# Four-layer cross-attention: keys and values of two attentions projected earlier and kept in DRAM

**Profile.** How to read it: one execution, slowest core, us unless ns; L and a number is a source line. 1 busy time by engine, 2 the same in 40 slices (tenths; PEclk the granted TensorE clock), 3 DMA queues, 4 the chain that set the end, 5 groups by cost and what they waited for, 6 DMA issues and landing times.

```text
span 2023.5 us, 41622 instructions
## 1 busy us (share of the span) xinstructions
PE 1846.2 (91%) x13220; PEld 1613.4 (80%) x13220; DVE 1407.4 (70%) x3923; ACT 1305.9 (65%) x3606; POOL 651.7 (32%) x777
## 2 busy tenths in 40 slices
PE   4989888887889999979999997999999989999988
PEld 3766666665779999968999986889999869999977
DVE  3888898987366666666666667666666666666655
ACT  3988899998266666646666664366666556666642
POOL 2122243333133333423333331043333423333311
PEclk7999999999899999999999999999999999999999
DMA  5632334431110001000010000101000101001000
GB/s 147 161 83 70 82 86 124 116 99 39 45 37 22 21 21 41 21 22 22 22 41 21 21 27 10 51 22 40 24 21 21 43 1 43 22 21 41 6 1 22
DMA packets 74448, 89.97 MB, mean 44 GB/s; under 512 B 9265, under 2 KB 67265, under 8 KB 74306
## 3 DMA queue, kind: packets, MB, share of 16 engines
q1 hardware_dynamic: 74306, 88.21, 15.4%
HBM read 74.54 MB, written 13.63 MB: 44 GB/s over the span
## 4 chain that ended last, share of the span: by engine, by line
PE 61%; DVE 7%; ACT 4%; issue 1%; POOL 0%; ACTq 0%
PE PS L1459 17%; PE PS L1475 9%; PE PS L1488 9%; PE PS L1399 8%; PE PS L1373 8%; PE PS L1388 5%; PE PS L1564 2%; PE PS L1446 2%; DVE vr_lo L1901 1%; ACT vr_hi L1617 1%; DVE gb_lo L2019 1%; DVE gb_hi L2030 1%; PE PS L1493 0%; DVE kf L1847 0%; DVE nmaxb L1934 0%
## 5 line engine op out<-in xcount | busy, mean ns | idle before, releaser
L1638 ACT ACTIVATE shared<-PS,nmaxb 128x257 f32<-128x257 f32 x512 | 238.6, 473 | 79.9 <-DVE nmaxb L1934 79.8
L734 ACT ACTIVATE pr<-sm,nmax 128x256 f32<-128x256 f32 x512 | 253.6, 499 | 24.9 <-DVE nmax L1048 24.6
L1767 POOL TENSOR_TENSOR shared<-shared,rsb 128x512 f32<-128x512 f32 x256 | 267.2, 1044 | 0.0
L1765 POOL TENSOR_TENSOR p_key<-shared,rsb 128x2 f32 (+1 forms) x256 | 49.7, 194 | 628.0 <-DVE rsb L1939 628.0
L1625 ACT ACTIVATE pT_hi<-PS 128x512 fp32r<-128x512 f32 x256 | 153.2, 599 | 146.2 <-PE PS L1388 144.9
L1912 DVE TENSOR_TENSOR pT_lo<-PS,pT_hi 128x512 fp32r<-128x512 f32 x256 | 174.8, 683 | 21.8 <-ACT pT_hi L1625 21.8
L619 PE MATMUL PS<-ident,pr 128*128 128x128 f32 x1024 | 161.7, 282 | 24.8 <-ACT pr L734 13.1
L606 PE MATMUL PS<-k_pad,q_st 128*128 128x256 f32 x512 | 125.1, 327 | 55.7 <-DVE nmax L1048 36.1
L1934 DVE TENSOR_REDUCE nmaxb<-PS 128x2 f32<-128x514 f32 x256 | 174.7, 683 | 0.1
L1475 PE MATMUL PS<-pT_hi,vr_hi 128*128 128x256 f32 x512 | 156.0, 305 | 14.0 <-DVE vr_lo L1901 8.8
L1887 DVE SCALAR_TENSOR_TENSOR kT_lo<-PS,bc,kT_hi 128x256 fp32r<-128x256 f32 x256 | 112.1, 479 | 72.4 <-ACT kT_hi L1609 71.8
(11 more groups left out here) (255 smaller groups left out, 6074.4 us busy)
## 6 DMA issues: line engine op xcount, KB each, us to landing
scr<-qk SPq DMA_DIRECT2D x96, 128.0 KB, 2.4
q_st<-scr SPq DMA_DIRECT2D x96, 128.0 KB, 2.5
k_pad<-scr SPq DMA_DIRECT2D x128, 64.0 KB
stage_k<-in_wk SPq DMA_DIRECT2D x32, 256.0 KB, 3.5
stage_q<-in_wq SPq DMA_DIRECT2D x32, 256.0 KB, 4.1
stage_v<-in_wv SPq DMA_DIRECT2D x32, 256.0 KB, 4.3
stage_o<-in_wo SPq DMA_DIRECT2D x32, 256.0 KB, 2.7
k_pad<-scr SPq DMA_DIRECT2D x128, 32.0 KB
```

The lines of the kernel that those rows point to most:

```text
L734: e = nc.scalar.activation(pr[:, i % 4, qt * S:(qt + 1) * S], sm[:, i % 3, qt * S:(qt + 1) * S], ACT.Exp, bias=nmax[:, i % 4, qt:qt + 1], ...
L1638: e = nc.scalar.activation(pb[:, sl, qt, 0:S + 1], PS[:, 2 * (s % 2) + qt, 0:S + 1], ACT.Exp, bias=nmaxb[:, sl, qt:qt + 1], accum_out=sumb ...
L1767: nc.gpsimd.tensor_tensor(pb[:, sl, :, 0:S], pb[:, sl, :, 0:S], rsb[:, sl, :].unsqueeze(2).to_broadcast([P, 2, S]), ALU.mult).then_inc(nor ...
```

**Starting point.**

| | value |
|---|---|
| time, median of three | 2029.83 us |
| the profiled execution: time / span | 2025.28 us / 2023.5 us |
| granted TensorE clock, mean over the span | 0.974 |
| busy share PE / PEld / DVE / ACT / POOL | 91% / 80% / 70% / 65% / 32% |
| data moved | 89.97 MB, mean 44 GB/s |
| chain that ended last, PE's share | 61% |
| chain, largest lines | L1459 17%, L1475 9%, L1488 9%, L1399 8%, L1373 8%, L1388 5% |

**Task.**

```python
def _cross_attention(q_in, kv_in, wq, bq, wk, bk, wv, bv, wo, bo, bias_k, bias_v):
    # q_in (4, 256, 256) is the layer-normed x; kv_in is ctx; wq, wk, wv (256, 2048), wo (2048, 256)
    qh = (q_in @ wq + bq).reshape(b, q_len, H, K)      # H = 16, K = 128
    kh = (kv_in @ wk + bk).reshape(b, t, H, K)
    vh = (kv_in @ wv + bv).reshape(b, t, H, K)
    kh = concatenate([kh, bias_k]); vh = concatenate([vh, bias_v])   # one more key and value
    weights = softmax(einsum('bqhk,bthk->bhqt', qh, kh) / sqrt(K))
    return einsum('bhqt,bthk->bqhk', weights, vh).reshape(b, q_len, H * K) @ wo + bo

x = x + _cross_attention(layer_norm(x), xf_1, ...)     # first attention of the layer
x = x + _cross_attention(layer_norm(x), xf_2, ...)     # second attention
x = x + gelu(layer_norm(x) @ w_fc1 + b_fc1) @ w_fc2 + b_fc2
```

**Patch.** The keys and values of the first attention of each large layer are projected inside the small layers. There are 16 rounds (2 layers x 8 pairs), each of four key jobs and four value jobs, in all 128 side jobs `kv`, one in a step, from step 24 on, in steps that have no other side job, and never in every sixth step. GpSimd splits their weights. The key job leaves PSUM through ScalarE (with its bias), the value job through VectorE, both as plain float32, and a DMA stores each (256 KB) to DRAM (`k_raw`, `v_raw`). The split of the small MLP's weights moves from steps 227 and 246 to 250 and 244.

In the large layers the first attention (a == 0) has no `k` and `v` jobs. Two pairs of DMAs a head pair load the float32 keys and values back; ScalarE writes the high part and GpSimd the low part (`raw_hi`, `raw_lo`). The second attention (a == 1) keeps its table. What is left of the jobs of a pair in the first attention keeps its order and its steps.

```diff
+    KV_FROM, KV_STEPS = 24, []
+    for s in range(KV_FROM, U):
+        if s not in taken and (s - KV_FROM) % 6:
+            KV_STEPS.append(s)
+    KV = [(r, kind, i) for r in range(2 * PAIRS) for kind in "kv" for i in range(4)]
+    for i, s in enumerate(KV_STEPS):
+        side(s, "kv", i)
...
+            def kv_out(i):
+                r, kind, b = KV[i]
+                l, p = divmod(r, PAIRS)
+                sp.wait_ge(ring_free, JOB["kv", i] + 1)
+                if kind == "k":
+                    x, h = divmod(b, 2)
+                    sp.dma_start(k_raw[l, p, x, :, h * BANK:(h + 1) * BANK], kv_slot(i)).then_inc(kv_st[i % 4], 16)
+                else:
+                    sp.dma_start(v_raw[l, p, :, 2 * b:2 * b + 2, :],
+                                 kv_slot(i).rearrange("p (r n) -> p r n", r=2)).then_inc(kv_st[i % 4], 16)
...
+            def raw_job(i, ps):
+                r, kind, b = KV[i]
+                if b == 0:
+                    t.wait_ge(kvw_lo[kind], r + 1)
+                wh, wl = kvw[kind]
+                if kind == "k":
+                    x, h = divmod(b, 2)
+                    c, w = slice(h * BANK, (h + 1) * BANK), slice(x * BK, (x + 1) * BK)
+                    n = 0
+                    for dt in range(DT):
+                        for lhs, rhs in hi_passes(wh[:, dt, w], wl[:, dt, w], ctx_hi[:, dt, c], ctx_lo[:, dt, c]):
+                            mm = nc.tensor.matmul(ps, lhs, rhs, start=(n == 0), stop=(n == 5))
+                            n += 1
+                    return mm
...
+            def kv_split(r, kind):
...
+                nc.gpsimd.tensor_scalar(hi[:], stage[kind][:], 1.0, None, ALU.mult).then_inc(kvw_hi[kind], 1)
+                g.wait_ge(kvw_hi[kind], r + 1)
+                nc.gpsimd.tensor_tensor(lo[:], stage[kind][:], hi[:].bitcast(F32), ALU.subtract).then_inc(kvw_lo[kind], 1)
...
-    STEP = [
-        [("pv", 1, 0), ("k", 1, 0), ("v", 0)],
-        [("v", 1), ("k", 1, 1), ("key",)],
-        [("pv", 1, 1), ("q", 1, 0)],
-        [("o", 0), ("o", 1)],
-        [("pv", 0, 0), ("v", 2), ("q", 1, 1)],
-        [("o", 2), ("o", 3), ("v", 3)],
-        [("pv", 0, 1), ("k", 0, 0), ("q", 0, 0)],
-        [("k", 0, 1), ("q", 0, 1)],
+    STEPS = [
+        [
+            [("pv", 1, 0)],
+            [("key",)],
+            [("pv", 1, 1), ("q", 1, 0)],
+            [("o", 0), ("o", 1)],
+            [("pv", 0, 0), ("q", 1, 1)],
+            [("o", 2), ("o", 3)],
+            [("pv", 0, 1), ("q", 0, 0)],
+            [("q", 0, 1)],
+        ],
...
+    RAW = [[("k", 1, 0)], [("k", 1, 1)], [("v", 0)], [("v", 1)], [("v", 2)], [("v", 3), ("k", 0, 0)], [], [("k", 0, 1)]]
...
+            def raw_hi(at, p, kind, i, h):
...
+                    nc.scalar.activation(kT[i][0][:, 2 * h:2 * h + 2, 0:S],
+                                         mst1[:, i, h * BANK:(h + 1) * BANK].rearrange("p (b n) -> p b n", b=2),
+                                         ACT.Copy).then_inc(rk_hi, 1)
...
+                    nc.scalar.activation(vr[0][:, 2 * i:2 * i + 2, :], mst2[:, 2 * i:2 * i + 2, :], ACT.Copy).then_inc(rv_hi, 1)
...
+            def raw_lo(at, p, kind, i, h):
...
+                    nc.gpsimd.tensor_tensor(vr[1][:, 2 * i:2 * i + 2, :], mst2[:, 2 * i:2 * i + 2, :],
+                                            vr[0][:, 2 * i:2 * i + 2, :].bitcast(F32), ALU.subtract).then_inc(rv_lo, 1)
```

More of the change, by code:

```diff
@@ L191, in program @@
     lns = sbt(small, "lns", [P, RT])
+    kv_more = sbt(small, "kv_more", [P, 2, BANK])
+    kv_pace = sbt(small, "kv_pace", [P, 8])
     mask = sbt(small, "mask", [P, 2, 2, S])
@@ L196, in program @@
     ctx_rows = sbt(scope, "ctx_rows", [P, RT, D])
+    scope.close()
+    scope = ExitStack()
+    kvw = {k: [sbt(scope, f"kvw_{k}_{y}", [P, DT, 2 * BK], F32R) for y in ("hi", "lo")] for k in "kv"}
     scope.close()
@@ L274, in program @@
     hs_lo = sem("hs_lo")
+    kvw_ld = {k: sem(f"kvw_ld_{k}") for k in "kv"}
+    kvw_hi = {k: sem(f"kvw_hi_{k}") for k in "kv"}
+    kvw_lo = {k: sem(f"kvw_lo_{k}") for k in "kv"}
+    kv_hi = sem("kv_hi")
+    kv_st = [sem(f"kv_st{i}") for i in range(4)]
     m1_in = sem("m1_in")
@@ L338, in program @@
         ACT_AT.setdefault(step + 1, []).append(job)
[L339 removed]
+        dve_step = max(dve_step, step + (1 if job[0] == "kv" else 2))
+        DVE_AT.setdefault(dve_step, []).append(job)
     HI_ORDER = [job for _, _, job in side_pe if job[0] in ("cturn", "xturn", "k", "q", "turn")]
@@ L343, in program @@
     HLO_N = {job: n + 1 for n, job in enumerate(HLO_ORDER)}
+    DVE_STEP = {job[1]: step for step, jobs in DVE_AT.items() for job in jobs if job[0] == "kv"}
+    W1_AT = KV_STEPS[-1] + 2
     G_ORDER = [job for _, _, job in side_pe if job[0] == "g"]
@@ L446, in _ @@
             table += [(end_of(*divmod(k - 2, B)) + 2, "mask", k) for k in range(2, 12)]
+            table += [(DVE_STEP[i] + 1.5, "kvout", i) for i in range(len(KV))]
+            for r in range(2 * PAIRS):
+                for i, kind in ((0, "k"), (4, "v")):
+                    table.append((4 + 0.5 * i if r == 0 else KV_STEPS[8 * r - 8 + i] + 1, "kvw", r, kind))
             for gi, x in enumerate(GROUPS):
@@ L474, in _ @@
             sp.dma_start(mws2[:], io["s_w2"].rearrange("(t p) n -> p t n", p=P)).then_inc(m2_in, 16)
-            for kind in "kqvo":
+            for kind in "qo":
                 load(sp, 0, 0, kind)
+            for i in range(4):
+                sp.wait_ge(kv_st[i], 16 * (len(KV) // 4))
         @block.tensor
@@ L517, in run @@
                     mm = out_job(job, ps)
+                elif kind == "kv":
+                    mm = raw_job(job[1], ps)
                 elif kind == "g":
@@ L522, in run @@
                 mm.then_inc(ring_full, 1)
+            def raw_job(i, ps):
+                r, kind, b = KV[i]
+                if b == 0:
+                    t.wait_ge(kvw_lo[kind], r + 1)
+                if i == 0:
+                    t.wait_ge(ring_free, JOB["cturn", B - 1] + 1)
+                wh, wl = kvw[kind]
[8 more added lines that the diff above has]
+                    return mm
+                for q in range(2):
+                    c = slice((2 * b + q) * P, (2 * b + q + 1) * P)
+                    n = 0
+                    for dt in range(DT):
+                        for lhs, rhs in hi_passes(ctx_hi[:, dt, c], ctx_lo[:, dt, c], wh[:, dt, :], wl[:, dt, :]):
+                            mm = nc.tensor.matmul(ps[:, q * S:(q + 1) * S], lhs, rhs, start=(n == 0), stop=(n == 5))
+                            n += 1
+                return mm
             def project(job, ps):
@@ L703, in run @@
                     e.then_inc(side_hi, 1)
+                elif kind == "kv" and KV[job[1]][1] == "k":
+                    r, _, b = KV[job[1]]
+                    l, p = divmod(r, PAIRS)
+                    ac.wait_ge(ring_full, n + 1)
+                    kv_free(ac, job[1])
+                    nc.scalar.activation(kv_slot(job[1]), ps, ACT.Identity,
+                                         bias=vcol("att", 2 * l * ATT_W + (2 * p + b // 2) * HEADV + 1)).then_inc(kv_hi, 1)
                 elif kind == "g":
@@ L873, in _ @@
                                                 ALU.mult).then_inc(ma_ready, 1)
+                if s == KV_FROM - 2:
+                    kv_split(0, "k")
+                    kv_split(0, "v")
+                for r in range(1, 2 * PAIRS):
+                    if s == KV_STEPS[8 * r - 8 + 3] + 1:
+                        kv_split(r, "k")
+                    if s == KV_STEPS[8 * r - 8 + 7] + 1:
+                        kv_split(r, "v")
                 if s == 21:
@@ L923, in run @@
                     e.then_inc(ring_free, 1)
+                elif kind == "kv":
+                    if KV[job[1]][1] == "k":
+                        v.wait_ge(kv_hi, job[1] // 8 * 4 + job[1] % 8 + 1)
+                        nc.vector.memset(kv_pace[:, job[1] % 8:job[1] % 8 + 1], 0.0).then_inc(ring_free, 1)
+                    else:
+                        v.wait_ge(ring_full, n + 1)
+                        kv_free(v, job[1])
+                        nc.vector.tensor_copy(kv_slot(job[1]), ps).then_inc(ring_free, 1)
                 elif kind == "v":
@@ L1158, in program @@
     b_root = sem("b_root")
+    k_ld = [sem(f"k_ld{x}") for x in range(2)]
+    v_ld = [sem(f"v_ld{h}") for h in range(2)]
+    rk_hi = sem("rk_hi")
+    rk_lo = sem("rk_lo")
+    rv_hi = sem("rv_hi")
+    rv_lo = sem("rv_lo")
     RING = [5, 6, 7]
@@ L1218, in n_hi @@
         return sum(j[0] in HI for j in js)
-    J_MID, H_MID = len(flat(STEP)), n_hi(flat(STEP))
-    assert 2 * J_MID % NR == 0
+    for _a in range(2):
+        assert UNROLL[_a] * len(flat(STEPS[_a])) % NR == 0 and (PAIRS - 2) % UNROLL[_a] == 0
     bb_ = dict(count)
@@ L1264, in steps @@
         def steps(self, first, last):
-            return FIRST[self.a] if first else LAST[self.a] if last else STEP
```

(90 more changed lines are left out.)

169 lines of the change are left out of this document (123 added, 46 removed).

**Outcome.** The kernel now needs 2.4% more time.

The changed kernel takes 2077.84 us (median of four runs, 2076.56 to 2081.54) against 2029.93 us of the kernel before, measured beside it. The ratio is 1.0236, 95% interval 1.0217 to 1.0255: 2.4% slower. The execution profiled took 2076.56 us.

A forecast was written before the change was run, and what follows sets the result against it. The prediction took TensorE as the large attentions' limit, with TensorE, ScalarE and VectorE nearly full in the small layers; 2029.8 - 155 (large layers' gain) + 132 (small layers' growth) = 2007 us, range 1968 to 2055.

The forecast's parts named there:

- 155 us of gain in the large layers: Large layers' first attentions: 9.3 us times 16 pairs, 149 us, plus about 6 us from two shorter prologues.
- 132 us of loss in the small ones: Small layers: growth from the 128 moved jobs, between 129 us if idle time fills and 184 us if nothing is absorbed.
- A pair of 30 us: First attentions of the large layers: a pair falls from 39.3 us to 30 us, with 27.8 us of TensorE work left.
- steps 7, 0 and 1 are now so short that ScalarE or a latency ends them: Large first attentions: these light steps keep a pair at 30 us, above its 27.8 us of TensorE work.
- GpSimd, at about 23 us a pair: Large first attentions: GpSimd rises from 15 to about 23 us a pair and stays under TensorE.
- The uneven steps: Large first attentions: steps 7, 0 and 1, so short that ScalarE or a latency ends them; a pair of 30 us.
- 9.3 us times 16 pairs: Large first attentions: each of 16 pairs shortens from 39.3 to 30 us, 149 us gained.
- 184 us of work in the small layers, of which 55 us fill idle time: 132 us: Small layers: 128 jobs bring 184 us of TensorE work; filling about 55 us idle leaves 129 us growth, taken as 132.
- The size of a job: Projection jobs: 1.44 us of TensorE for twelve matmuls of 256 columns, assumed the same for six of 512.
- That TensorE sets the small layers' length now: Small layers: TensorE's growth covers the 44 us of evacuations added to each of ScalarE and VectorE.
- The way to the other side: Small layers absorb nothing (184 us), light pairs last 31 us (139 us gained with prologues): 2075 us; slower overall had 0.26.

**Why the prediction was wrong.**

The kernel was forecast at 2007 us, faster, and took 2078 us. The forecast set 155 us of gain in the large layers against 132 us of loss in the small ones; measured, between the two profiled executions, were 98.6 and 149.9 us. A pair is the eight steps in which a large attention does two of its heads; each attention has eight pairs.

**The main cause.** No TensorE work was removed: it was busy 1846.2 us before and 1848.5 us after. The 128 projections were moved into small layers that had next to no real gaps for them, where they cost 149.9 us, and the large layers gave back only 98.6 us, because what replaced the projections there arrived late. The second part decides the sign: with the stored values split one step earlier (and the second head's keys two steps later) and the next pair's query weights loaded ahead of the stored keys and values, the kernel took 2019.3 us (ratio to before 0.9949), while the small layers stayed as slow as in the changed kernel (639.5 against 637.5 us). So 58.5 us of the 2077.8 us are those two orders: about 36 us in the twelve middle periods (378.8 to 343.0 us) and 22 us in the first and last pairs and prologues of the large layers.

**A pair of 30 us, because "steps 7, 0 and 1 are now so short that ScalarE or a latency ends them".** This is the step that failed, and it decided the sign. It looked for the limit in the engines' sums per step and held GpSimd, at about 23 us a pair, to be safe. A pair lasted 31.2 us with 28.2 us of TensorE's busy time (27.8 us forecast), and the idle time sat in steps 4 and 6: TensorE stood 0.88 and 1.42 us before the product with the values, each time until 0.1 us after GpSimd had written their low part. Before the change VectorE wrote that part and TensorE waited 0.3 us at most for it in a middle pair. GpSimd had time enough; it got to the work too late, since its program placed the split one step before its use, behind a normalisation that waits for the sums of ScalarE's exponentials. With the split a step earlier the kernel took 2050.4 us. The uneven steps named in the forecast cost little: with them unchanged, and both orders mended, a pair lasted 28.6 us.

**A wait behind the wait.** With the values split earlier alone, a pair still lasted 30.0 us, set by the query weights, whose load (4.5 to 5.2 us) stood in one in-order queue behind loads that waited for buffers. Moving it first brought 31 us behind the earlier split, but only about 6 us alone (2071.4 us, one execution). The forecast did not look at the queue's order in the large layers. The Trainium skill says in "DMA: Bandwidth & Descriptors", section "Anatomy of one DMA" (written for GpSimd's DMAs), that DMA engines do not wait on semaphores and that the issuing sequencer waits before it dispatches. The trace agrees for these loads of SyncE's queue: in the changed kernel the query weights' load was issued 0.5 us after the low part of the values that the load ahead of it waited for.

**"9.3 us times 16 pairs."** The multiplier was wrong too. Two periods of every attention are not a full middle pair. The twelve middle periods took 378.8 us against 471.2, a gain of 92.4 us or 7.7 us each. All the rest, first and last pairs and both prologues, gained 98.6 - 92.4 = about 6 us, where the forecast had 4 x 9.3 + 6 = 43 us. This is the largest of the misses, 37 us; the middle periods missed by 19 us and the small layers by 18. From the first scores of the first large attention to the second pair's output projection the time went only from 52.7 to 49.6 us, though TensorE had 104 projection matmuls less there, about twelve jobs. Three things are seen in it. TensorE waited another 4.6 us for values; with both orders mended it did not, and the rest outside the middle periods gained about 29 us and not 6. The projections that had filled the latency of the layer norm were gone. And TensorE, with more idle time, was granted a lower clock, for which the forecast had no term: 0.86 in this part of the first large layer, where it had been 1.00, and 0.81 from 1395 to 1449 us in the second one, where it had been 0.99 (1305 to 1350 us). Two products with the values took 2.90 us each at the 1.2 GHz level and not 1.44 us. An estimate of the clock's part is 0.14 times 49.6 plus 0.19 times 54 us, 17 us at most. With both orders mended the clock in the first pair was still 0.88, so the orders do not explain it alone; what it cost was not isolated.

**184 us of work in the small layers, of which 55 us fill idle time: 132 us.** The stretch grew by 149.9 us, so 34 us of the 184 were absorbed and not 55. The size of a job was about right: the twelve matmuls of a value job started over 1.40 us (300.25 to 301.65 us). TensorE's busy time rose by 162.4 us and its idle time fell by 12.5 us; the other 22 us or so are put down, without a test, to the way busy time counts overlapping matmuls.

That TensorE sets the small layers' length now was forecast and is borne out: with the results leaving PSUM 8 columns wide and not 512, on ScalarE and VectorE, the small layers ended at 638.5 us, not sooner. But a second limit lies below it. With five sixths of the moved matmuls left out the small layers ended at 573.1 us, 85.5 us above the 487.6 us of before, and with narrow results too at 557.0 us. The clock granted there was 0.91 and 0.92, against 0.95 before, which can explain up to 27 and 20 us of it (estimates); the matmuls that were kept are about 31 us. Why the gaps could not be filled was not isolated; in that last run TensorE was seen waiting for side jobs to leave the banks that all side jobs share.

The Trainium skill's "Perfetto Trace Analysis", section on the most-contended engine, says that matmul busy share is a poor measure of how near TensorE is to its limit and that weight-load busy share, with the arithmetic done against the peak, serves better. Up to the mark that share was 62% before and 73% after, while it reached 91% in the large pairs before, so by it there was room for the moved work. The measured filling (12.5 us less idle time, 149.9 us more length) does not bear that out here.

**The way to the other side** was priced at 2075 us, nothing absorbed in the small layers and a pair of 31 us in the large ones. The result of 2078 us is close to that total by luck: the small layers cost 149.9 us and not 184, and the large ones gave back 98.6 us and not 139. Its pair of 31 us was right in size, for another reason.

**What to carry to other kernels.**

Moving work between stages pays only by the idle time that it fills where it arrives minus the idle time that it leaves where it was; write down both before the move, with the clock that TensorE is granted in each. Where a load and a split replace a product, check when the replacement is ready against when its consumer asks for it; here one step ahead was too late and two were enough. An engine at 70% can still be the one that TensorE waits for, and behind the first late arrival the next one is already standing. And count the full periods of a loop apart from its first and last.

**What the runs showed that was not expected.**

- A fault of order can hide the next: the same move of one load was worth 6 us alone and 31 us once the values came early.
- Leaving out about 154 us of TensorE work (an estimate; 107.5 us of busy time) from a stretch where TensorE sets the length brought 64 us, and taking about 55 us of work off VectorE and ScalarE brought nothing while TensorE was full, but 16 us once it was not. These are single executions.
- The GpSimd subtraction of 128x512 took 1.27 to 1.30 us with both inputs in SBUF, where VectorE had needed 0.69 us with one input in PSUM. The same subtraction for the keys took 1.19 to 1.21 us. With ten of these a pair, two of them for weights, GpSimd was 70% busy in the middle pairs (131.7 of 187.7 us); that was no limit in the sum, only their place was.
- A product with the values of twelve matmuls took 1.43 us in the middle pairs and 2.90 us in the first pair, where the granted clock had fallen to 0.50 from 743 to 749 us behind an idle time of 2.6 us: the work taken out of the first pair left idle time there, and the granted clock was lower with it (0.86 against 1.00).
